# Local attention layers: rounds written out instead of looped, and a new place for two groups of matrix products in TensorE's step

### What does this kernel compute?

```python
def attn_layer(x, Wqkv, qs, ksc, Wo):
    qkv = x @ Wqkv                      # 128 -> 3 * 1024: 16 heads of 64
    q, k, v = ...
    q = l2norm(q) * qs ; k = l2norm(k) * ksc
    q, k = rotated by cos/sin tables
    out = local_attention(q, k, v)      # windows of 32, each looks at itself and the one before
    return out @ Wo
...
sim = jnp.einsum('bhwie,bhwje->bhwij', bq, bk2) * QK_SCALE
attn = jax.nn.softmax(masked sim, -1)
out = jnp.einsum('bhwij,bhwje->bhwie', attn, bv2)
...
for i in range(6):
    x = attn_layer(shift_tokens(x), ...) + x
    x = ffn_layer(shift_tokens(x), ...) + x
```

### What was edited?

All five loops over rounds are replaced by loops of the program's generator, so that their bodies are written out. In TensorE's step, `attend` with its waits moves from behind projection 3 to behind projection 4 (the products of feed-forward pieces 1 and 2 now stand ahead of it, piece 0's behind it), and the output projection moves from ahead of projection 5 to behind it. No operation is added or removed.

```diff
-                with sp.Fori(L * BATCH + 1, L * BATCH + BATCH - 1) as T:
+                for T in range(L * BATCH + 1, L * BATCH + BATCH - 1):
...
-            with pool.Fori(0, ROUNDS - 1) as T:
+            for T in range(0, ROUNDS - 1):
...
                 if has_a:
                     project(Tn, i_n, 2)
                 score(T, i)
-                if has_c:
-                    before_attend(Tc * (TILES // 2 * 160) + (i_c // 2 * 160 + 160), i_c % 2, job + 6)
                 if has_a:
                     project(Tn, i_n, 3)
-                if has_c:
-                    attend(i_c % 2)
-                if piece == 0:
-                    ff_var(F, g)
-                elif piece == 1:
+                if piece == 1:
                     ff_gate(F, g, 0)
                     ff_gate(F, g, 1)
                 elif piece == 2:
...
                 if has_a:
                     project(Tn, i_n, 4)
                 if has_c:
-                    project_out(Tc, i_c, t * 2 + 1, job + 8)
+                    before_attend(Tc * (TILES // 2 * 160) + (i_c // 2 * 160 + 160), i_c % 2, job + 6)
+                    attend(i_c % 2)
+                if piece == 0:
+                    ff_var(F, g)
                 if has_a:
                     project(Tn, i_n, 5)
+                if has_c:
+                    project_out(Tc, i_c, t * 2 + 1, job + 8)
                 if piece == 3:
                     ff_out(F, g)
...
-            with pe.Fori(1, ROUNDS - 1) as T:
+            for T in range(1, ROUNDS - 1):
...
-            with act.Fori(1, ROUNDS - 1) as T:
+            for T in range(1, ROUNDS - 1):
...
-            with dve.Fori(1, ROUNDS - 1) as T:
+            for T in range(1, ROUNDS - 1):
```

### What did one profiled run look like?

How to read it: one execution, slowest core, us unless ns; L and a number is a source line. 1 busy time by engine, 2 the same in 40 slices (tenths; PEclk the granted TensorE clock), 3 DMA queues, 4 the chain that set the end, 5 groups by cost and what they waited for, 6 DMA issues and landing times. The chain is left out here.

```text
span 6581.1 us, 176810 instructions
## 1 busy us (share of the span) xinstructions
PE 5641.2 (86%) x68448; PEld 3000.9 (46%) x68448; DVE 4274.9 (65%) x6118; ACT 3981.7 (61%) x7279; POOL 3115.9 (47%) x2540
## 2 busy tenths in 40 slices
PE   6898899979995776679999998999888888988997
PEld 2333333333331222245555555555555555555554
DVE  3888211166656889866666666666666666666665
ACT  4333344436664655457767777777677677766776
POOL 2555000030003444456666666666566666666664
PEclk8999899989997887889999999999999999999998
DMA  0000000020000000032222222222222222222222
GB/s 23 1 0 0 26 0 0 0 51 15 18 2 3 1 0 0 24 98 58 59 67 70 58 57 79 58 60 60 73 57 60 63 73 55 60 67 67 57 60 59
DMA packets 180689, 269.82 MB, mean 41 GB/s; under 512 B 40960, under 2 KB 67279, under 8 KB 178895
## 3 DMA queue, kind: packets, MB, share of 16 engines
q1 hardware_dynamic: 179790, 257.63, 15.0%
HBM read 42.99 MB, written 12.78 MB: 8 GB/s over the span
## 5 line engine op out<-in xcount | busy, mean ns | idle before, releaser
L2290 DVE TENSOR_TENSOR d_rotated<-d_p_bank,d_rotary 128x1024 f32<-128x1024 f32 x768 | 940.4, 1224 | 955.8 <-ACT d_squares L2121 952.4
L1861 POOL TENSOR_TENSOR d_units<-d_rotated,d_inverse_norms 128x512 f32<-128x512 f32 x768 | 966.0, 1282 | 1052.7 <-ACT d_inverse_norms L2139 1052.7
L1909 PE MATMUL d_p_bank<-d_w_qkv,d_x 128*128 128x512 f32 x2304 | 1208.6, 614 | 100.6 <-issue 49.2
L1854 POOL TENSOR_TENSOR d_rotated<-d_rotated 128x512 f32<-128x512 f32 x768 | 967.9, 1274 | 348.2 <-DVE d_rotated L2290 347.7
L2121 ACT ACTIVATE d_squares<-d_p_bank 128x512 f32<-128x512 f32 x768 | 829.7, 1080 | 466.8 <-PE d_p_bank L1909 463.0
L1921 PE MATMUL d_t_bank<-ident,d_units 128*128 128x128 f32 x3072 | 442.4, 286 | 117.8 <-ACT d_q_turned L2148 109.0
L557 POOL TENSOR_TENSOR c_state_times_c<-c_state,c_c_rows 128x512 f32<-128x512 f32 x256 | 347.2, 1378 | 408.7 <-DVE c_state L658 336.3
L1921 PEld LDWEIGHTS d_t_bank<-ident,d_units 128*128 128x128 f32 x3072 | 357.0, 145 | 398.6 <-ACT d_q_turned L2148 242.4
L1964 PE MATMUL d_t_bank<-d_probs_turned,d_v_windows 64*64 64x32 f32 x24576 | 438.0, 221 | 98.5 <-issue 98.3
L1964 PEld LDWEIGHTS d_t_bank<-d_probs_turned,d_v_windows 64*64 64x64 f32 x24576 | 400.0, 136 | 260.0 <-issue 259.7
L1909 PEld LDWEIGHTS d_p_bank<-d_w_qkv,d_x 128*128 128x128 f32 x2304 | 374.8, 192 | 310.3 <-issue 199.3
(11 more groups left out here) (344 smaller groups left out, 10368.2 us busy)
## 6 DMA issues: line engine op xcount, KB each, us to landing
d_v_windows<-d_v SPq DMA_DIRECT2D x1152, 128.0 KB, 2.4
d_v_windows<-d_v SPq DMA_DIRECT2D x768, 64.0 KB, 2.0
d_w_qkv<-in_d_wqkv SPq DMA_DIRECT2D x36, 256.0 KB, 5.6
q_q_all<-q_parts_dram SPq DMA_DIRECT2D x128, 64.0 KB
rotary_of_layers<-d_rotated SPq DMA_DIRECT2D x5, 1024.0 KB, 3.9
d_rotary<-rotary_of_layers SPq DMA_DIRECT2D x10, 512.0 KB, 5.7
q_parts_dram<-q_q_parts SPq DMA_DIRECT2D x8, 384.0 KB, 10.1
d_w_o<-in_d_wo SPq DMA_DIRECT2D x6, 512.0 KB, 7.1
```

The lines of the kernel that those rows point to most:

```text
L1854: pool.tensor_tensor(rot[:, n, 0, :], rot[:, n, 0, :], rot[:, n, 1, :], ALU.add).then_inc(rope_sum, 1)
L1861: pool.tensor_tensor(unit_qk[:, n, :, :].rearrange("p h d -> p d h"), rot[:, n, 0, :].rearrange("p (d h) -> p d h", h=8), inv_n[:, 8 * n:8 ...
L1909: pe.matmul(p_b[n % 2][:, :], lhsT=xs[i % 2][:, :], rhs=w_qkv[:, n * LANES:n * LANES + LANES], start=True, stop=True).then_inc(proj, 1)
L2290: dve.tensor_tensor(out, x, turn, ALU.mult).then_inc(rope_ready, 1)
```

### How fast was the old version?

| | us |
|---|---|
| median of 3 runs | 6579.34 (6564.58 to 6581.73) |
| the profiled execution's own time | 6583.13 |
| its span in the profile | 6581.1 |
| busy in the span: TensorE | 5641.2 (86%) |
| busy in the span: VectorE | 4274.9 (65%) |
| busy in the span: ScalarE | 3981.7 (61%) |
| busy in the span: GpSimd | 3115.9 (47%) |
| stretch 2900 to 6560 us: TensorE busy | 3283.39 of 3660.00, granted clock 0.98 |

### Did it help?

Run time went down by 2.4%.

| | before | changed |
|---|---|---|
| median, us | 6579.6 (6564.58 to 6581.73, 4 runs) | 6417.93 (6414.1 to 6427.41, 4 runs) |
| ratio | | 0.9761, 95% interval 0.9743 to 0.9779 |
| busy TensorE, us | 5641.2 | 5582.1 |
| instructions | 176,810 | 168,706 |
| stretch of the local layers, mean granted clock | 2900 to 6560 us: 0.98 | 2900 to 6390 us: 1.00 |

The account below looks back on a forecast made before the run. TensorE was taken as the engine nearest its limit in the local layers, the others following through short handovers. 6579 - 145 (returns) - 10 (order) = 6424, rounded to 6425 us; range 6365 to 6500.

Parts of the forecast that it names:

- the loops' returns: Local layers: four engines' loops each jump back 21 times; a return costs about 6.9 us, so writing them out saves 145 us.
- the new order: TensorE's step in the local layers: fewer attend holes against later exponentials, 0 to 0.1 us a step gained, 10 us over 192.
- 1.9 us of other holes: Holes inside the products of the last tile's step, unrelated to the jump, taken off the 8.8 us difference between score gaps.
- The one straight round end used for comparison: Place where the loop is only entered, in straight code; scores 17.0 us apart, against 25.8 us across one return.
- TensorE's hole: Across one return in the local layers: 2.36 us idle in TensorE that no other engine explains.
- slow starts of the others behind it: Across the same return, the other engines start slowly behind TensorE's 2.36 us hole; no separate size given.
- attend's move: Two more projection products between attend and the score group should shorten holes like the 1.04 us one in attend.
- The executed instructions, and so the fetches, stay the same in number: Claim that writing out the 21 returns leaves the counts of executed instructions and fetches unchanged.
- The feared other side: Later exponentials lengthen every step 1 us net, 192 us; jumps return only 100 us; about 6670 us. Chance of slower: 0.06.
- up to about 1 us: Delay allowed for exponentials, inverse norms and GpSimd's normalising, because ScalarE copies attended values first; next step's transposes wait.

### Why was the prediction right, and where two errors met?

The forecast was 6425 us (6365 to 6500); 6417.93 us was measured. It was built from two terms: 145 us for the loops' returns and 10 us for the new order. The first was 30 us too large and the second 37 us too small, so that the sum came out 7 us off is luck; that the returns are the main part of the gain is not.

1. **Main cause: the returns of the loops, 115 us of the 162.** It was argued that a return costs time in TensorE and that writing the rounds out gives this back. That was right: with all rounds written out and the old order kept, the kernel took 6464.69 us instead of 6579.71. The end of a round, from the last tile's scores to the next round's first, fell from 22.9 us (median) to 17.4 us, and 21 x 5.5 us is 115 us. By the means (23.7 and 17.6 us) it is 127 us; the two profiled executions differ by 123 us.

2. **The size was off: 145 us forecast, 115 measured.** The step that was mis-sized took one return (25.8 us, less 1.9 us of other holes, against 17.0 us) as the price of all. It was the slowest of the 21, and one of the 8 after which the second projection ran at the lower clock; the median was 22.9 and the mean 23.7 us. The one straight round end used for comparison, 17.0 us, was a short one: with the rounds written out in the old order they have a median of 17.4 and a mean of 17.6 us. So a return cost 5.5 (medians) to 6.1 us (means) instead of 6.9.

3. **Whose return it was.** The forecast named TensorE's hole and "slow starts of the others behind it". TensorE's rounds written out alone gave 58 us (6521.97), all the other engines' alone 11 us (6568.22), TensorE's and ScalarE's together 117 us (6458.65 against 6576.01). So two returns matter, and they lie beside each other: take TensorE's away and ScalarE's, 2.1 us at the round's end examined, comes to light. The returns of VectorE, GpSimd and the DMA queue's engine cost nothing measurable even then. (GpSimd's loop has 23 rounds and 22 returns, not 22 and 21 as was said; one of them lies inside the 17.0 us taken as straight. It changes nothing.) The forecast did not name the clock: at the return that it priced, the granted clock was 0.77 of full over the 15 us around and behind the hole, and the second projection behind it took 1.92 us instead of 1.02. At 8 of the 21 returns that projection was so slow.

4. **The changed order: 10 us forecast, 47 us measured.** The forecast weighed only attend's move: holes inside its products that end, against ScalarE being later. For that move it was about right. The holes did end (101.9 us to 10.3 us of "issue" in the group, from the kernel with only the output projection moved to the changed one), and most of them came back as waits ahead of the transposes (42 us more) and the projections (17 us more); the time fell by 12 us, which is within the uncertainty. What was not priced at all was the other half of the diff. With the output projection moved behind projection 5 and nothing else changed in the order, the kernel took 6429.81 us, 35 us less than in the old order. ScalarE's waits for projection products ahead of its copies of v fell from 96.8 to 20.5 us, and TensorE's idle time ahead of its transposes from 102.0 to 77.9 us. That this is how the 35 us came about is read from the trace and was not tested by itself.

5. **The two moves depend on each other.** With attend moved and the output projection left ahead of projection 5 the kernel took 6527.66 us, 110 us more than the changed one, because the output projection came right behind attend and stood 174 us for ScalarE's copies of its result. In these kernels attend's move did no harm only with projection 5 between the two.

6. **"The executed instructions, and so the fetches, stay the same in number" was wrong, without effect on the sum.** The profile counts 176,810 before and 168,706 after, with the same number of matmuls, vector and scalar operations: what went is the loops' own. The packets of the two instruction queues fell too, from 590 and 309 to 529 and 206.

7. **The feared other side** (each step 1 us longer, 6670 us) did not come. The lateness did come, and did not lengthen the steps: GpSimd's normalising began 13.5 us after a step's scores in the changed kernel and 12.8 us with the rounds written out and the old order (median of the steps), 0.6 us of the "up to about 1 us" that was allowed for.

### What carries over to other kernels?

A hardware loop whose body feeds several coupled engines cost time here at each return (5.5 to 6.1 us), and the engines' returns overlapped: writing out one engine's loop brings only the difference to the next slowest. Price a return over all returns against straight crossings of the same place, not from one, and for a sum by the mean: the one that was looked at here was the slowest of 21. When a diff moves two groups, price each move: put a group so that another engine's work on its result is covered by independent work, and move a product that another engine waits for ahead of one for which nobody waits.

### What did the runs show of the hardware?

- **A return hides a second hole, and it is TensorE's own.** After a return TensorE ran one projection and four transposes, then stood again; from its first product to the product after the second hole it took 3.36 us here (4668.45 - 4665.09), and 3.09 us at another return (4826.87 - 4823.78). The profile puts the second hole down to ScalarE's copy, but in the program these transposes wait for the copies of the step before. The second hole is there at all 21 returns of the kernel before (0.2 to 1.8 us), ends 2.8 to 3.4 us after the start of the first product where it is longer than 0.6 us, is there at 20 of 21 in the kernel in which TensorE returns and all others are written out, and at none in the kernel in which TensorE alone is written out. That it is again late instructions is likely and not shown. TensorE alone returning, then TensorE alone written out, each at the end of round 11:

```profile
4651.36 1.12 PE L1909 MATMUL d_p_bank<-d_w_qkv,d_x 128*128 128x512 f32 x2 [2.43 <-issue]
4652.32 0.60 PE L1921 MATMUL d_t_bank<-ident,d_units 128*128 128x128 f32 x4
4654.45 0.66 PE L1921 MATMUL d_t_bank<-ident,d_units 128*128 128x128 f32 x4 [1.53 <-ACT d_q_turned L2148]
```

```profile
4640.38 1.04 PE L1921 MATMUL d_t_bank<-ident,d_units 128*128 128x128 f32 x8
```

The other return of the kernel before:

```profile
4823.78 1.12 PE L1909 MATMUL d_p_bank<-d_w_qkv,d_x 128*128 128x512 f32 x2 [2.37 <-issue]
...
4826.87 0.66 PE L1921 MATMUL d_t_bank<-ident,d_units 128*128 128x128 f32 x4 [1.53 <-ACT d_q_turned L2148]
```

- **Holes inside dense groups of small products sit at fixed places of the program.** In the looped kernel, attend in the last step of a round breaks after its 111th product in every one of the 22 looped rounds; here rounds 9 and 10:

```profile
4341.50 1.83 PE L1964 MATMUL d_t_bank<-d_probs_turned,d_v_windows 64*64 64x32 f32 x111
4344.09 0.44 PE L1964 MATMUL d_t_bank<-d_probs_turned,d_v_windows 64*64 64x32 f32 x17 [0.77 <-issue]
...
4495.11 1.83 PE L1964 MATMUL d_t_bank<-d_probs_turned,d_v_windows 64*64 64x32 f32 x111
4497.70 0.44 PE L1964 MATMUL d_t_bank<-d_probs_turned,d_v_windows 64*64 64x32 f32 x17 [0.77 <-issue]
```

  With the rounds written out and the old order the place wanders, by 10 or 11 products a round (66, then 56, in the same step of rounds 9 and 10):

```profile
4301.98 1.23 PE L1964 MATMUL d_t_bank<-d_probs_turned,d_v_windows 64*64 64x32 f32 x66
4303.57 1.13 PE L1964 MATMUL d_t_bank<-d_probs_turned,d_v_windows 64*64 64x32 f32 x62 [0.36 <-issue]
...
4448.49 1.02 PE L1964 MATMUL d_t_bank<-d_probs_turned,d_v_windows 64*64 64x32 f32 x56
4450.12 1.25 PE L1964 MATMUL d_t_bank<-d_probs_turned,d_v_windows 64*64 64x32 f32 x72 [0.62 <-issue]
```

  With only the output projection moved, a kernel of another timing, the breaks come after the same products in the same rounds (66 and 56 again, and 119, 108, 98, 87 in rounds 4 to 7 of both kernels). So the break goes with the place in the program and not with the data or with the other engines. That fits the Trainium skill, "Runtime: NRT & Kernel Launch", Instruction fetch mechanics, which has instructions refilled in blocks and calls the crossing of a block's end mostly hidden. That these holes are such crossings is an inference. They were not hidden here: 0.2 to 1.0 us as a rule where the score group and attend, 256 small products with their weight loads, stood with one projection product between them. With further products between them (the changed kernel) nearly all of attend's holes were gone, while those in the score group stayed (29.9 us of "issue" before, 31.8 us after).
- A removed hole is not a gain by itself. 92 us of holes left attend by its move, and the median fell by 12 us, not clear of the uncertainty.
